# A decoder layer with routed experts: two tiles of the first expert gathered and computed while the last token group is placed

### What is the reference?

```python
x = hidden_states.reshape(N, d)                       # N = 4096, d = 512
logits = x @ Wg.T                                     # 8 experts
top_v, top_i = jax.lax.top_k(logits, K)               # K = 2
gates = jax.nn.softmax(top_v, axis=-1)
...
onehot = jax.nn.one_hot(flat_e, E, dtype=jnp.int32)
pos = jnp.cumsum(onehot, axis=0) - 1                  # place within the expert, in token order
...
keep = pos_f < cap                                    # cap = 1280
exp_batches = jnp.zeros((E, cap, d), x.dtype).at[flat_e, pos_safe].set(x[tok], mode='drop')
h = jnp.einsum('ecd,edf->ecf', exp_batches, W1)
inp, gate = jnp.split(h, 2, axis=-1)
h = jax.nn.gelu(inp, approximate=False) * gate
exp_out = jnp.einsum('eci,eid->ecd', h, W2)
...
out = jax.ops.segment_sum(contrib, tok, num_segments=N)
```

### What does the change do?

The slots of expert 0 get 256 more places in the table, ahead of all others. Pairs of the first six groups fill these first. The table of those two tiles is read back after group 5 is scattered, GpSimd gathers their rows at the start of the last group's turn, and TensorE transposes them after that group's exponent sums. After the group's value products TensorE computes an up pass of 256 columns and two output tiles for them, with the transposes of the next four tiles in between. ScalarE and VectorE split the weights of expert 0, and the last group's normalisation, gates and counts are put between their steps of this pass. The order of the first expert's weight pieces in the DMA queue moves with it. The expert loop then starts behind these two tiles, with expert 0's count lowered by the places used.

```diff
+SOON, SOON_TILES = GROUPS - 2, 2
+SOON_SLOTS = SOON_TILES * P
+SLOTS = EX * CAP + SOON_SLOTS
...
+    soon_hi = alias("soon_hi", [P, FJ, SOON_SLOTS], F32R, one_at + 8192 * 5 + 4096)
+    soon_lo = alias("soon_lo", [P, FJ, SOON_SLOTS], F32R, sc_at + 32)
...
-                    first_pieces(range(STG, STG + 2))
+                    first_pieces(range(STG + 2, STG + 3))
                 sp.wait_ge(s_x2t, (g + 1) * TI)
                 sp.dma_start(out_g[g], xr[g % 4][:]).then_inc(s_out, 16)
+                if g == SOON:
+                    sp.wait_ge(s_scat, 16 + 16 * TI * TOPK * SOON)
+                    sp.dma_start(etab_soon[:], table_t[:, 0:SOON_TILES]).then_inc(s_etab, 16)
+                    first_pieces(range(STG, STG + 2))
+                if g == GROUPS - 1:
+                    first_pieces(range(STG + 3, STG + 6))
...
-            first_pieces(range(STG + 2, W1P))
+            first_pieces(range(STG + 6, WP))
             sp.wait_ge(s_out, 16 * GROUPS)
             sp.wait_ge(s_x3, 16 * GROUPS)
             sp.wait_ge(s_scat, 16 + 16 * TI * TOPK * GROUPS)
-            sp.dma_start(etab_next[:], table_t[:, 0:ET]).then_inc(s_etab, 16)
+            sp.dma_start(etab_next[:], table_t[:, SOON_TILES:SOON_TILES + ET]).then_inc(s_etab, 16)
             for i in range(CHUNKS[0]):
                 sp.wait_ge(s_xg0[i], 16)
             sp.wait_ge(s_gscat, 16 * TI * TOPK)
-            sp.dma_start(etab_next[:], table_t[:, 0:ET]).then_inc(s_etab, 16)
-            first_pieces(range(W1P, WP))
...
+            def gather_soon():
+                pool.wait_ge(s_etab, 16)
+                pool.wait_ge(s_x3, 16 * SOON)
+                for i in range(SOON_TILES):
+                    p.indirect_dma_start(
+                        out=xg[:, i, :], out_offset=None, in_=x3d,
+                        in_offset=bass.IndirectOffsetOnAxis(ap=etab_soon[:, i, 0:1], axis=0)).then_inc(s_xg, 16)
+            def add_soon():
+                for i in range(SOON_TILES):
+                    pool.wait_ge(s_yev, i + 2)
+                    pool.wait_ge(s_add, 16 + 16 * i)
+                    p.indirect_dma_start(
+                        out=out, out_offset=bass.IndirectOffsetOnAxis(ap=etab_soon[:, i, 0:1], axis=0),
+                        in_=ost[i][:], in_offset=None, compute_op=ALU.add).then_inc(s_add, 16)
...
+                if g == SOON + 1:
+                    gather_soon()
...
             pool.wait_ge(s_meta, 1)
-            pool.wait_ge(s_etab, 16)
+            pool.wait_ge(s_etab, 32)
+            pool.wait_ge(s_xet, SOON_TILES)
             for i in range(CHUNKS[0]):
                 p.indirect_dma_start(
                     out=xg[:, i, :], out_offset=None, in_=x3d,
                     in_offset=bass.IndirectOffsetOnAxis(ap=etab_next[:, i, 0:1], axis=0)).then_inc(s_xg0[i], 16)
             scatter_last_gates()
+            add_soon()
...
+            def rows_hi(first, tiles):
+                for i in tiles:
+                    act.wait_ge(s_xet, first + i + 1)
+                    a.activation(xe_hi[:, :, i * P:(i + 1) * P],
+                                 pt[i % 2][:].rearrange("p (k t) -> p k t", k=KC), ACT.Copy).then_inc(s_xehi, 1)
...
+                if g == GROUPS - 1:
+                    rows_hi(0, range(SOON_TILES))
+                    for s in range(2, STG + 2):
+                        split(0, s)
                 squares_3(g)
                 if g == GROUPS - 2:
-                    for s in range(4):
+                    for s in range(2):
                         split(0, s)
-                gate_exp(g)
                 if g + 1 < GROUPS:
+                    gate_exp(g)
                     score_exp(g + 1)
                     late_q(late(g, 1))
-            normalise3(GROUPS - 1)
-
-            def evac_x(first, tiles):
-                for i in tiles:
-                    act.wait_ge(s_xet, first + i + 1)
-                    a.activation(xe_hi[:, :, i * P:(i + 1) * P],
-                                 pt[i % 2][:].rearrange("p (k t) -> p k t", k=KC), ACT.Copy).then_inc(s_xehi, 1)
-
-            for s in range(4, W1P):
-                split(0, s)
-            evac_x(0, range(CHUNKS[0]))
+            for j in range(FJ + 1):
+                if j < FJ:
+                    act.wait_ge(s_h, j + 1)
+                    if j >= 2:
+                        act.wait_ge(s_hp, j - 1)
+                    a.activation(gl[j % 2][:, 0:SOON_SLOTS], pg[:, j % 2, 0:SOON_SLOTS], ACT.Gelu).then_inc(s_gl, 1)
+                if j >= 1:
+                    act.wait_ge(s_hp, j)
+                    a.activation(soon_hi[:, j - 1, :], hp[(j - 1) % 2][:, 0:SOON_SLOTS], ACT.Copy).then_inc(s_hghi, 1)
+                if j == 1:
+                    split(0, STG + 2)
+                if j == 2:
+                    normalise3(GROUPS - 1)
+                if j == 3:
+                    split(0, STG + 3)
+                if j == 4:
+                    act.wait_ge(s_out, 16 * (GROUPS - 1))
+                if 4 <= j < FJ:
+                    split(0, W1P + j - 4)
+            gate_exp(GROUPS - 1)
+            for i in range(SOON_TILES):
+                act.wait_ge(s_y, i + 2)
+                a.activation(ost[i][:], pj[i][:], ACT.Copy, scale=etab_soon[:, i, 1:2].bitcast(F32)).then_inc(s_yev, 1)
+                rows_hi(SOON_TILES, range(2 * i, 2 * i + 2))
...
+            def turn_soon():
+                pe.wait_ge(s_xg, 16 * SOON_TILES)
+                for i in range(SOON_TILES):
+                    pe.wait_ge(s_btev, last[i])
+                    for k in range(KC):
+                        ins = nc.tensor.transpose(pt[i][:, k * P:(k + 1) * P], xg[:, i, k * P:(k + 1) * P], ident[:])
+                    ins.then_inc(s_xet, 1)
...
+                if not more_groups:
+                    turn_soon()
...
-            pe.wait_ge(s_meta, 1)
-
-            def turn_first_rows():
-
-                for i in range(CHUNKS[0]):
+            def turn_first_rows(tiles):
+                for i in tiles:
                     pe.wait_ge(s_xg0[i], 16)
                     if i >= 2:
-                        pe.wait_ge(s_xelo, i - 1)
+                        pe.wait_ge(s_xelo, SOON_TILES + i - 1)
                     for k in range(KC):
                         ins = nc.tensor.transpose(pt[i % 2][:, k * P:(k + 1) * P], xg[:, i, k * P:(k + 1) * P], ident[:])
                     ins.then_inc(s_xet, 1)
-            turn_first_rows()
+            pe.wait_ge(s_xelo, SOON_TILES)
+            for j in range(FJ):
+                pe.wait_ge(s_w_lo, j + 1)
+                if j < 2:
+                    pe.wait_ge(s_x2t, GROUPS * TI - 1 + j)
+                else:
+                    pe.wait_ge(s_hp, j - 1)
+                for half in range(2):
+                    m = slice(half * P, (half + 1) * P)
+                    for k in range(KC):
+                        ins = three(pg[:, 2 * half + j % 2, 0:SOON_SLOTS], w1_hi[:, j, k, m], w1_lo[:, j, k, m],
+                                    xe_hi[:, k, 0:SOON_SLOTS], xe_lo[:, k, 0:SOON_SLOTS], k == 0, k == KC - 1)
+                ins.then_inc(s_h, 1)
+            pe.wait_ge(s_w_lo, WP)
+            pe.wait_ge(s_sinv, GROUPS)
+            pe.wait_ge(s_posev, GROUPS)
+            for i in range(SOON_TILES):
+                m = slice(i * P, (i + 1) * P)
+                for j in range(FJ):
+                    if i == 0:
+                        pe.wait_ge(s_hglo, j + 2)
+                    ins = three(pj[i][:], soon_hi[:, j, m], soon_lo[:, j, m], w2_hi[:, j, :], w2_lo[:, j, :],
+                                j == 0, j == FJ - 1)
+                ins.then_inc(s_y, 1)
+                turn_first_rows(range(2 * i, 2 * i + 2))
+            pe.wait_ge(s_meta, 1)
...
+                link(v.tensor_scalar(offs[:], ef[:], 0.5, float(SOON_SLOTS) if g < SOON else used_soon[:, 0:1],
+                                     ALU.is_gt, ALU.mult))
+                link(v.scalar_tensor_tensor(efs[:], ef[:], float(CAP), offs[:], ALU.mult, ALU.add))
...
-                v.scalar_tensor_tensor(slot[:], ef[:], float(CAP), pe_[:], ALU.mult, ALU.add)
+                v.scalar_tensor_tensor(slot[:], pe_[:], 0.0 if g < SOON else unused[:, 0:1], efs[:], ALU.add, ALU.add)
...
+                if g == SOON - 1:
+                    link(v.tensor_scalar(unused[:], carry[:, 0:1], -1.0, float(SOON_SLOTS), ALU.mult, ALU.add))
+                    link(v.tensor_scalar(unused[:], unused[:], 0.0, None, ALU.max))
+                    link(v.tensor_scalar(used_soon[:], unused[:], -1.0, float(SOON_SLOTS), ALU.mult, ALU.add))
...
+            def rows_lo_of(first, tiles):
+                for i in tiles:
+                    dve.wait_ge(s_xehi, first + i + 1)
+                    low(xe_lo[:, :, i * P:(i + 1) * P], pt[i % 2][:].rearrange("p (k t) -> p k t", k=KC),
+                        xe_hi[:, :, i * P:(i + 1) * P]).then_inc(s_xelo, 1)
...
                 else:
+                    rows_lo_of(0, range(SOON_TILES))
```

(138 more changed lines are left out.)

13 lines of the change are left out of this document (6 added, 7 removed).

### What does the profiler show before the change?

The page is one execution under the profiler, slowest core; times in us unless marked ns, Lnnn a source line. Parts: engine busy times, 40 slices in busy tenths (PEclk is TensorE's granted clock), DMA queues, the critical chain, the costliest instruction groups (busy, mean ns, idle before and its releaser), DMA issues.

```text
span 1507.8 us, 21734 instructions
## 1 busy us (share of the span) xinstructions
PE 1429.8 (95%) x7294; PEld 1201.5 (80%) x7295; DVE 643.3 (43%) x1410; ACT 605.5 (40%) x1010; POOL 372.4 (25%) x368
## 2 busy tenths in 40 slices
PE   5999999999986499999999999999999999999997
PEld 4768887787864388888988988899889888898886
DVE  6635666567876352211532631245422431243111
ACT  4534554258765353212532532255423432253222
POOL 3302232127666412010212112022212112021111
PEclk9999999999996699999999999999999999999999
DMA  9400221219556565021632532056424422053122
GB/s 209 42 16 29 84 85 56 84 57 222 120 135 180 122 204 122 21 38 14 159 93 29 152 97 42 3 136 181 85 82 97 90 91 42 4 135 70 14 42 28
DMA packets 80676, 132.45 MB, mean 88 GB/s; under 512 B 31954, under 2 KB 32082, under 8 KB 79604
## 3 DMA queue, kind: packets, MB, share of 16 engines
q1 hardware_dynamic: 63956, 97.67, 23.8%
q0 software_dynamic: 16672, 34.16, 12.4%
HBM read 93.90 MB, written 37.91 MB: 87 GB/s over the span
## 4 chain that ended last, share of the span: by engine, by line
PE 83%; POOL 4%; DMA 4%; DVE 3%; ACT 3%; issue 2%; SPq 0%; POOLq 0%; ACTq 0%; DVEq 0%
PE pg L971 16%; PE pg L973 16%; PE pg L972 16%; PE pj L971 9%; PE pj L973 9%; PE pj L972 9%; POOL slot_table L609 3%; PE pt L1332 2%; PE pj L1206 1%; DMA out_rows<-ost,etab 1%; PE pt L989 1%; DMA stage<-w 1%; PE pg L1172 1%; POOL qT L581 1%; PE pg L1234 1%
## 5 line engine op out<-in xcount | busy, mean ns | idle before, releaser
L971 PE MATMUL pg<-xe_hi,w_hi 128*128 128x512 f32 (+2 forms) x1088 | 390.0, 358 | 1.5 <-issue 1.5
L973 PE MATMUL pg<-xe_hi,w_lo 128*128 128x512 f32 (+2 forms) x1088 | 389.6, 358 | 0.0
L972 PE MATMUL pg<-xe_lo,w_hi 128*128 128x512 f32 (+2 forms) x1088 | 389.6, 358 | 0.0
L1844 DVE TENSOR_TENSOR hp<-gl,pg 128x512 f32<-128x512 f32 x136 | 93.5, 687 | 593.4 <-ACT gl L942 588.7
L686 POOL DMA_INDIRECT out_rows<-ost,etab x62 | 97.9, 1579 | 754.6 <-ACT ost L926 361.7
L942 ACT ACTIVATE gl<-pg 128x512 f32<-128x512 f32 x136 | 81.3, 598 | 375.9 <-PE pg L973 367.7
L971 PEld LDWEIGHTS pg<-xe_hi,w_hi 128*128 128x128 f32 x1088 | 205.7, 189 | 29.6 <-issue 1.9
L972 PEld LDWEIGHTS pg<-xe_lo,w_hi 128*128 128x128 f32 x1088 | 205.7, 189 | 27.7
L973 PEld LDWEIGHTS pg<-xe_hi,w_lo 128*128 128x128 f32 x1088 | 205.6, 189 | 27.6
L971 PE MATMUL pj<-w_hi,hg_hi 128*128 128x512 f32 x464 | 183.4, 395 | 0.0
L973 PE MATMUL pj<-w_hi,hg_lo 128*128 128x512 f32 x464 | 180.8, 390 | 0.0
(11 more groups left out here) (239 smaller groups left out, 1989.0 us busy)
## 6 DMA issues: line engine op xcount, KB each, us to landing
stage<-w SPq DMA_DIRECT2D x96, 512.0 KB
xr<-x SPq DMA_DIRECT2D x8, 1024.0 KB, 10.2
out_rows<-xr SPq DMA_DIRECT2D x8, 1024.0 KB
x_rows<-xn SPq DMA_DIRECT2D x8, 1024.0 KB
x_in<-x SPq DMA_DIRECT2D x7, 1024.0 KB, 5.3
late_xT<-xT_hi SPq DMA_DIRECT2D x2, 1024.0 KB, 3.9
late_xT<-xT_lo SPq DMA_DIRECT2D x2, 1024.0 KB, 6.0
xT_hi<-late_xT SPq DMA_DIRECT2D x2, 1024.0 KB
```

The lines of the kernel that those rows point to most:

```text
L971: nc.tensor.matmul(o, lh, rh, start=start, stop=False)
L972: nc.tensor.matmul(o, lh, rl, start=False, stop=False)
L973: return nc.tensor.matmul(o, ll, rh, start=False, stop=stop)
L1844: v.tensor_tensor(hp[j % 2][:], gl[j % 2][:], pg[:, 2 + j % 2, :], ALU.mult).then_inc(s_hp, 1)
```

### What were the times without the change?

| | before |
|---|---|
| time, median of 3 runs | 1515.95 us (1513.93 to 1516.6) |
| profiled execution, own time | 1509.47 us |
| its span | 1507.8 us |
| TensorE matmul busy | 1429.8 us (95%) |
| TensorE weight load busy | 1201.5 us (80%) |
| VectorE busy | 643.3 us (43%) |
| ScalarE busy | 605.5 us (40%) |
| GpSimd busy | 372.4 us (25%) |

### What was predicted before the run?

The bound was taken to be TensorE's hole between the last token group and the first expert. 33 us saved less a first full pass 16 to 17 us later gains about 16.5 us: 1499 us, range 1490 to 1509.

### Faster or slower?

The edit hardly moved the run time (-0.33%).

The changed kernel takes 1510.47 us (median of 20 runs, 1505.36 to 1516.02); the kernel before, run beside it, 1514.52 us (20 runs). The ratio is 0.9967 with a 95% interval of 0.9955 to 0.998: faster by 0.33%, about 5 us (the two medians lie 4.05 us apart), where 16.5 us were forecast and 1490 us was the low and 1509 us the high end of the range. The profiled execution took 1506.71 us, its span is 1504.8 us.

What follows compares the result with a forecast made beforehand.

Steps and rivals of the forecast that it cites:

- 33 us saved in the later part less a first pass 16 to 17 us later: Expert 0's later work shrinks by 33 us, its first full pass starts 16 to 17 us later: gain about 16.5 us.
- TensorE has a hole before the first expert, and what is moved into it comes off the end: Between last token group and first expert (516.64 us) TensorE waits 25.10 us for rows; work moved there shortens the end.
- The early pass costs 23 us and two output tiles 11, and 33 us leave the later part: Moved work takes 34 us at full clock; expert 0's second pass shrinks from 45.2 to 23 us and loses two output tiles.
- Expert 0 has two passes of four tiles: In the expert loop, expert 0 was taken to have two four-tile passes, the second shrinking from 45.2 to 23 us.
- The early pass starts at 493 us: After cross-attention results leave PSUM and soon rows are split, with group 7 slipping a few us, the pass starts at 493.
- The block ends at 533 and the first pass follows at once: Early pass, outputs and four transposed tiles end at about 533 us; the first full pass then starts 16 to 17 us later than before.
- Strongest way to the other side, 1529 us: the clock stays at 0.50 through the whole block: Weight pieces and VectorE break up the early pass: 68 us instead of 34, first full pass at about 563; slower 0.09.

### Why was the prediction right in its direction and wrong in its size?

**Main cause.** The work that was moved (an up pass of 256 columns, here the early pass, and two output tiles) fitted into the hole as forecast, but it has joints, the places where TensorE goes from one piece of work to the next, and the forecast had set them to nearly nothing. From the last group's exponent sums to the next expert's first pass the kernel took 110.1 us before and 107.7 us after. Without any loss at the joints it would have been an estimated 93.0 us: 19.9 up to the early pass, as measured; 23.0 for it and 12.7 for its two output tiles with the transposes of the next four tiles, both as in later two-tile turns of the expert loop at full clock; 1.5 for the hand-over as in the kernel before; 35.9 for expert 0's last two tiles (such a turn took 821.47 to 857.34 us in the kernel before). That is 17.1 us less than before, near what was forecast. Of these, 14.7 us were lost:

- 5.8 us more at the hand-over to the expert loop (7.3 us of wait where 1.5 were there before). TensorE's sequencer stood 5.70 and 3.11 us in two branches on its way to the two-tile code, and the pass began 0.4 us after the second; its operands had been ready since 540.08, 3.3 us into the wait. With that code first in the loop, the branch took 0.065 us and the wait was 2.5 us, but a branch of 5.36 us stood behind the pass instead and the time stayed at 0.9964 of the kernel before.
- 3.0 us in front of the early output tiles, for the last piece of the second weight, split last on ScalarE and VectorE. With these splits one step earlier the wait was 0.6 us and the time 0.9947.
- 5.9 us, nearly all of it slow clock: after each wait TensorE's products came at the lower of the two levels first (0.21 us apart instead of 0.12 at 256 columns), 1.7 us in the early pass, 1.9 in the output tiles, 2.3 in the loop's first chunk.

With the two-tile turn made whole at the head of the loop, the splits earlier and two transposes moved, the kernel took 0.9927 (0.9904 to 0.9951) of the time before, against 0.9967 (0.9955 to 0.998) for the change: 11 us instead of 5. So closing a part of the joints together brought some 6 of the lost us back. What each is worth in time alone is not shown: the intervals of the single edits overlap that of the change, and of the profiled executions those with the earlier splits alone (103.0 us from the sums to the next expert's pass) and with all three edits (104.2) are clearly shorter than the changed kernel's 107.7, while with the whole two-tile turn alone it was 107.2, as new waits (2.1 us for VectorE inside the pass, 1.2 us at the turn's end) took back what the hand-over gave. The earlier splits and moved transposes with the two-tile branch merely put first, its jump now behind the narrow pass, gave 109.8. In the fastest kernel 5.8 us of the hand-over were still open.

In the forecast's own terms, 33 us saved in the later part less a first pass 16 to 17 us later: 30.5 us were saved (expert 0's chunk, 68.7 us before, 38.2 after), and the loop's first pass started 27.4 us later (544.08, 516.64 before). That leaves 3.1 us in these two executions; the 20 runs of either kernel lie about 5 us apart.

Step by step:

- *TensorE has a hole before the first expert, and what is moved into it comes off the end.* Right: from the next expert's pass on, the kernels take 914.6 and 914.5 us.
- *The early pass costs 23 us and two output tiles 11, and 33 us leave the later part.* Near in size: the pass took 24.8 with 1.7 us of slow clock, the output tiles with the transposes 14.6 with 1.9, and expert 0's chunk in the loop went from 68.7 to 38.2 us, 30.5 less. The forecast took 45.2 us for every pass of 512 columns; that was the first one, with its start at the lower clock, and the next two in the kernel before took 43.7.
- *Expert 0 has two passes of four tiles.* Wrong. It has one; the second pass of 512 columns was expert 1's, which has three. Two tiles leave expert 0 either way, so the saving came out the same by luck, but it hid that the loop would begin with a two-tile pass, and so with the branch that stands last in the code.
- *The early pass starts at 493 us.* Right within 1.4 us: 494.44.
- *The block ends at 533 and the first pass follows at once.* Here the forecast failed: the block ended at 536.8 and the pass began at 544.08. The forecast put the hand-over at nothing (7.3 us), the wait for the last weight piece at nothing (3.0 us), and the clock at one slow stretch where there were three (5.9 us together).
- *Strongest way to the other side, 1529 us: the clock stays at 0.50 through the whole block.* It did not; it rose 3.5 us after the early pass began, but it was low again for 3.4 us from 521.8 and for 10.2 us from 538.9, at each of the two waits.

The Trainium skill's page "Runtime: NRT & Kernel Launch", section "Instruction fetch mechanics", says that a jump whose target has not been fetched holds the sequencer until a DMA has brought it. The trace agrees for the two jumps at the hand-over, 5.70 and 3.11 us, with a 16 KB instruction packet inside each.

### What carries over to other kernels?

Work moved into a hole brings joints of its own, and each has to be costed like the work: what the first instruction after it waits for on each engine, and at which clock it then runs. Where control flow chooses code, find out from the data which branch the first turn takes: its code should lie next in the program. A long pass in front of a jump did not hide it by its length here, but by the time that the sequencer was ahead of the matmuls: it came to the jump 4.2 us before the end of a pass of 512 columns and 2.3 us before the end of one of 256 columns, by an estimate from the spacing of the products (0.23 and 0.12 us) 18 to 19 products either way. A wait closed at one end of the short pass was worth nothing here while the same jump stood at its other end.

### What did the runs show of the hardware?

A jump over one or more whole passes to a place further on in the program than the sequencer had been cost TensorE's sequencer 3.1 to 5.7 us, eleven times in the eight kernels of this study, at least once in each. In the kernel before, where the sequencer came to it 4.2 us ahead of the end of the pass, nothing of its 3.57 us showed; behind a pass of 256 columns, 2.3 us ahead, 3.6 us of 5.4 did. Being new was not enough to make code slow: in the kernel before, the first jump into the two-tile pass, which an earlier slow jump had passed over, took 0.34 us (715.88), and the first jump into the four-tile pass, passed over in the same way in the kernel with the two-tile branch merely put first, 0.42 us (580.05). From 560 us on, no branch of the kernel before took over 0.35 us.

In the runs with the early block the semaphore of its second output tile, which tells ScalarE that the tile is done, rose late: 0.7 to 4.7 us after its last matmul was over (1.7 us in the changed kernel, 3.9 us in the fastest one), where such a signal otherwise came 0.4 us after the start of the last matmul, at its end. In all seven of these kernels it rose 2.7 to 3.4 us after GpSimd had issued the add of the first output tile's rows, which stands behind its gate scatters. The second spread, 0.6 us, is much the narrower, so GpSimd's chain may bound the hand-over this way; no run moved that add, and it stays open. In the fastest kernel this is most of the 5.8 us that are left at the hand-over.
